# Sorting the edge list on chip by ranks and permutation matmuls, in 60 half-destination buckets, in place of indirect DMAs

### What does this kernel compute?

```python
def rgcn_conv(h, src, dst, edge_type, w_rel, w_root, bias):
    num_nodes = h.shape[0]
    xw = jnp.einsum('nd,rde->rne', h, w_rel)
    msg = xw[edge_type, src]
    onehot = jax.nn.one_hot(edge_type, NUM_REL, dtype=h.dtype)
    count = jax.ops.segment_sum(onehot, dst, num_segments=num_nodes)
    inv = jnp.where(count > 0, 1.0 / jnp.maximum(count, 1.0), 0.0)
    msg = msg * inv[dst, edge_type][:, None]
    agg = jax.ops.segment_sum(msg, dst, num_segments=num_nodes)
    return agg + h @ w_root + bias
...
h = jnp.concatenate([layernorm(x), node_emb[node_type]], axis=-1)   # 1250 x 896
h = jax.nn.relu(rgcn_conv(h, ..., w_rel1, w_root1, b1))   # NUM_REL = 3
h = jax.nn.relu(rgcn_conv(h, ..., w_rel2, w_root2, b2))
h = jax.nn.relu(rgcn_conv(h, ..., w_rel3, w_root3, b3))
x = x + h
```

### What does the change do?

The 320 indirect DMAs, the padded slot table in DRAM and the load of the sorted list are gone. Edges are put into 60 buckets (relation, source tile, half of the destinations). Masks, a matmul that counts them by column, a scan along the columns and two small matmuls give each bucket's first slot; 60 pairs of matmuls, six after each node tile of the first early product, give each edge its slot, which VectorE selects by mask. Then, between the node tiles of the other seven early products, each of the 320 columns of edges is spread to its place by two accumulating matmuls with one-hot matrices that VectorE writes (slot tile, 373 columns; slot lane times destination and times source). The one-hots of the adjacency are 625 instead of 1,250 columns wide, in a ring of six instead of units of three tiles, and each bucket fills two PSUM banks instead of three. GpSimd splits all the early weights. The embedding rows are written while GpSimd computes the reciprocal root, and the normalised tiles are passed on one by one.

```diff
@@ -41,16 +41,18 @@
 PACKED_OVER = 4
 SPREAD = ((0, 112), (112, TP))
 PARTS = 16 * len(SPREAD)
-UNIT = 3
+HALF = N // 2
+HALVES = 2 * NBUCKET
+RING = 6
+PERM = 5
+BANKS2 = ((0, 512), (512, HALF - 512))
 
 
 def build(nc, a, out):
     E = a["src"].shape[0]
     EJ = E // EP
 
-    UNITS = E // (UNIT * 128) + NBUCKET + 1
-    ETILES = UNIT * UNITS
-    PAD_EDGE = (N + 50) * 128 + 127
+    ETILES = E // 128 + HALVES + 1
 
     ctx = ExitStack()
...
@@ -141,8 +143,8 @@
         onehot = ExitStack()
         iota_n = sb("iota_n", [128, N], F16, onehot)
         sorted_f = sb("sorted_f", [128, 2, ETILES], F32, onehot)
-        oh_dst = sb("oh_dst", [128, UNIT, N], F16, onehot)
-        oh_src = sb("oh_src", [128, UNIT, TP], F16, onehot)
+        oh_dst = sb("oh_dst", [128, RING, HALF + 1], F16, onehot)
+        oh_src = sb("oh_src", [128, RING, TP + 1], F16, onehot)
         zeros = sb("zeros", [128, 512], F16, onehot)
...
-        addr = sb("addr", [128, EJ], U32, edge)
-        pad_fill = sb("pad_fill", [128, ETILES], I32, edge)
-        sorted_p = sb("sorted_p", [128, ETILES], I32, edge)
-        sorted_i = sb("sorted_i", [128, 2, ETILES], I32, edge)
         pad_records = [sb(f"pad_records{i}", [128, cols, 4], F32, edge) for i, cols in enumerate(TABLE_COLS.values())]
+        lane_f = sb("lane_f", [128, EJ], F32, edge)
+        tile_f = sb("tile_f", [128, EJ], F32, edge)
+        dst1 = sb("dst1", [128, EJ], F32, edge)
+        src1 = sb("src1", [128, EJ], F32, edge)
+        perm_tile = sb("perm_tile", [128, PERM, ETILES + 1], F16, edge)
+        perm_dst = sb("perm_dst", [128, PERM, 128], F16, edge)
+        perm_src = sb("perm_src", [128, PERM, 128], F16, edge)
         early = ExitStack()
...
@@ -307,6 +308,13 @@
                 aggregation = r is not None and when == "late"
                 if product or aggregation:
                     yield n, c, r, g, product, aggregation, ahead and r is not None
+
+        def early_columns(n, m):
+
+            if n < 7:
+                return range(PERM * (NT * (n - 1) + m), PERM * (NT * (n - 1) + m + 1))
+            first = 6 * NT * PERM
+            return range(first + (EJ - first) * m // NT, first + (EJ - first) * (m + 1) // NT)
 
         def early_back_rows(z):
 
...
@@ -424,15 +431,8 @@
                 pool.wait_ge(sem("variance"), 1 + powers(tag))
                 pool.tensor_tensor(t[:TP, :], t[:TP, :], minus_half[:TP, :], ALU.pow).then_inc(sem("rstd_ready"), 1)
 
-            split_to(1)
-            pool.wait_ge(sem("padded"), 48)
-            pool.wait_ge(sem("addr_ready"), 1)
-            for j in range(EJ):
-                if j == 30:
-                    power("n0", rstd)
-                pool.indirect_dma_start(edge_dram[:, :], bass.IndirectOffsetOnAxis(ap=addr[:EP, j:j + 1], axis=0),
-                                        packed[:EP, j:j + 1], None).then_inc(sem("scattered"), 16)
-            split[0] = FIRST_LATE
+            split_to(0)
+            power("n0", rstd)
             split_to(FIRST_LATE + 1)
             power("deg", dinv)
             split_to(first_part - 1)
...
@@ -556,9 +555,7 @@
                     done = NT * (6 * L + z)
                     if stored and when == "early":
                         if z == 0:
-                            early_split(2)
-                        if z + 1 < 2 * NREL:
-                            early_split(3 + z)
+                            act.wait_ge(sem("slots_ready"), 1)
                         if c:
                             act.wait_ge(sem(f"early_out{r}"), EARLY_STORES)
                     elif stored:
...
@@ -584,29 +581,28 @@
                     else:
                         load_back(z)
 
-            def early_split(g):
-
-                _, k, n, _, _ = pieces[g]
-                act.wait_ge(sem("w_in"), 16 * (g + 1))
-                act.wait_ge(sem(pieces[g - 2][3]), pieces[g - 2][4])
-                act.activation(whi[:, g % 2, 0:k * n], wraw[:, 0:k * n], ACT.Copy).then_inc(sem("w_high"), 1)
-
             act.wait_ge(sem("h0_ready"), 1)
             spread(act, lambda lo, hi: bias_b[lo:hi, 0:896], all_rows(a["b1"]), "bias_in")
             transposed("t0", 7, ACT.Copy)
             relational(0, "early")
-            act.wait_ge(sem("scattered"), 16 * EJ)
-            act.dma_start(sorted_p[:, :], edge_dram.rearrange("(p t) o -> p (t o)", p=128)).then_inc(sem("sorted_in"), 16)
-            for r in range(NREL):
+            for r in range(2):
                 act.wait_ge(sem(f"early_out{r}"), 2 * EARLY_STORES)
-            act.nop().then_inc(sem("adj_free"), 2)
+            act.nop().then_inc(sem("adj_free"), 4)
             act.wait_ge(sem("y_full"), 8 * NT)
             load_back(0)
-            with act.Fori(0, NBUCKET // 2) as bh:
-                for u in range(2):
-                    act.wait_ge(sem("adj_full"), 2 * bh + u + 1)
-                    act.activation(row(adj, 2 * bh + u, 0, N), ps[:TP, 3 * u:3 * u + 3, :].rearrange("p a b -> p (a b)")[:, :N],
-                                   ACT.Copy).then_inc(sem("adj_free"), 1)
+
+            def adjacency(first, last):
+
+                with act.Fori(first, last) as bq:
+                    for q in range(4):
+                        act.wait_ge(sem("adj_full"), 4 * bq + q + 1)
+                        act.activation(row(adj, 2 * bq + q // 2, HALF * (q % 2), HALF * (q % 2 + 1)),
+                                       ps[:TP, 2 * q:2 * q + 2, :].rearrange("p a b -> p (a b)")[:, :HALF],
+                                       ACT.Copy).then_inc(sem("adj_free"), 1)
+
+            adjacency(0, 9)
+            act.wait_ge(sem("early_out2"), 2 * EARLY_STORES)
+            adjacency(9, NBUCKET // 2)
             relational(0)
             for L in (1, 2):
...
@@ -808,65 +804,72 @@
 
 
             dve.memset(zeros[:, :], 0.0)
-            dve.memset(ones16[:, :], 1.0)
-            dve.memset(slot[:EP, :], 0.0)
+            dve.memset(slot[:EP, :, :], 0.0)
+            dve.memset(cum[:, 0:1], 0.0)
             dve.wait_ge(sem("iota_ready"), 4)
-            for c in range(1, 3):
-                dve.tensor_scalar(pidx[:, c:c + 1], pidx[:, 0:1], float(128 * c), None, ALU.add)
             then(dve.tensor_scalar(ident[:, :], iota_n[:, :128], pidx[:, 0:1], None, ALU.is_equal))
             dve.memset(one_of[:, :], 1.0)
             dve.tensor_scalar(ident16[:, :], iota_n[:, :128], pidx[:, 0:1], None, ALU.is_equal)
-            dve.tensor_scalar(before[:, :], iota_n[:, :128], pidx[:, 0:1], None, ALU.is_gt)
-
-            dve.tensor_scalar(below[:, 0, :128], iota_n[:, :128], pidx[:, 0:1], None, ALU.is_gt)
-            for c in range(3):
-                dve.tensor_scalar(below[:, 1 + c, :], iota_n[:, :EJ], pidx[:, c:c + 1], None, ALU.is_gt)
+            dve.tensor_scalar(pick_col[:, :], iota_n[:, :184], 60.0, None, ALU.is_equal)
+            then(dve.tensor_scalar(before[:, :], iota_n[:, :128], pidx[:, 0:1], None, ALU.is_gt))
+            dve.scalar_tensor_tensor(pick_col[:, :], iota_n[:, :184], 124.0, pick_col[:, :], ALU.is_equal, ALU.add)
+            dve.scalar_tensor_tensor(pick_row[:, :], ident16[:, 0:64], 128.0, ident16[:, 64:128], ALU.mult, ALU.add)
+            for c in range(2):
+                dve.tensor_copy(earlier[:, 64 * c:64 * c + 64], before[:, 0:64])
+
             dve.wait_ge(sem("edges_in"), 3 * PARTS)
-            then(dve.tensor_scalar(src_tile[:EP, :], e_src[:EP, :], float(TP), None, ALU.is_ge))
-            for k in range(2, NT):
-                then(dve.scalar_tensor_tensor(src_tile[:EP, :], e_src[:EP, :], float(TP * k), src_tile[:EP, :],
-                                              ALU.is_ge, ALU.add))
-            dve.scalar_tensor_tensor(bucket[:EP, :], e_typ[:EP, :], float(NT), src_tile[:EP, :], ALU.mult, ALU.add)
-            then(dve.scalar_tensor_tensor(src_loc[:EP, :], src_tile[:EP, :], float(-TP), e_src[:EP, :], ALU.mult, ALU.add))
-
-            then(dve.scalar_tensor_tensor(packed_f[:EP, :], e_dst[:EP, :], 128.0, src_loc[:EP, :], ALU.mult, ALU.add))
-            dve.tensor_copy(packed[:EP, :], packed_f[:EP, :])
-            for b in range(NBUCKET):
-                ins = dve.tensor_scalar(mask[:EP, b, :], bucket[:EP, :], float(b), None, ALU.is_equal)
-            then(ins)
-            then(dve.tensor_reduce(tiles_f[:EP, :], mask[:EP, :, :], AX_X, ALU.add))
-            signal(dve.tensor_copy(row_cnt[:EP, :], tiles_f[:EP, :]), "row_counts", 1)
+            dve.tensor_scalar(second_half[:EP, :], e_dst[:EP, :], float(HALF), None, ALU.is_ge)
+            then(dve.tensor_scalar(src_tile[:EP, 0, :], e_src[:EP, :], 8389.0, None, ALU.mult))
+            then(dve.tensor_scalar(src_tile[:EP, 1, :], src_tile[:EP, 0, :], 20, None, ALU.arith_shift_right))
+            then(dve.scalar_tensor_tensor(kind[:EP, :], e_typ[:EP, :], float(NT), src_tile[:EP, 1, :], ALU.mult, ALU.add))
+            then(dve.scalar_tensor_tensor(bucket[:EP, :], kind[:EP, :], 2.0, second_half[:EP, :], ALU.mult, ALU.add))
```

(306 more changed lines are left out.)

51 lines of the change are left out of this document (24 added, 27 removed).

### What did one profiled run look like?

One profiled execution on the slowest core, in us unless ns is written; L12 is line 12 of the kernel. 1 busy time (PEld: TensorE's weight loads), 2 busy tenths in 40 slices (PEclk: granted clock), 3 DMA queues, 4 the chain that ended last, 5 costly groups with the idle time before them and its releaser, 6 DMA issues. The chain is left out here.

```text
span 3946.0 us, 67119 instructions
## 1 busy us (share of the span) xinstructions
PE 3088.5 (78%) x22117; PEld 2317.9 (59%) x22118; DVE 1732.4 (44%) x3349; ACT 828.9 (21%) x1590; POOL 813.5 (21%) x561
## 2 busy tenths in 40 slices
PE   4399946999999999999994573937877887763885
PEld 2266633556778888788884462825654665553663
DVE  8322206882121111211117544174676676667354
ACT  0101100110000000100001341002543654352451
POOL 2777772000001110011105322101000000002221
PEclk9999977999999999999996695968877988885896
DMA  3013322001200000000001453010000000003455
GB/s 98 6 34 79 77 47 53 0 0 46 68 4 28 28 15 23 16 24 24 24 21 42 145 194 77 20 51 20 1 12 13 1 13 13 13 9 115 137 180 165
DMA packets 89769, 190.92 MB, mean 48 GB/s; under 512 B 18772, under 2 KB 60226, under 8 KB 86656
## 3 DMA queue, kind: packets, MB, share of 16 engines
q1 hardware_dynamic: 53594, 94.85, 7.7%
q10 hardware_dynamic: 17662, 58.56, 5.7%
q0 software_dynamic: 18400, 36.02, 3.6%
HBM read 142.38 MB, written 46.62 MB: 48 GB/s over the span
## 5 line engine op out<-in xcount | busy, mean ns | idle before, releaser
L1388 PE MATMUL ps<-whi,hT_hi 128*125 128x384 f16 (+1 forms) x1840 | 623.7, 339 | 51.4 <-DVE early_lo L974 21.0
L1389 PE MATMUL ps<-wlo,hT_hi 128*125 128x384 f16 (+1 forms) x1840 | 622.4, 338 | 0.0
L1390 PE MATMUL ps<-whi,hT_lo 128*125 128x384 f16 (+1 forms) x1840 | 621.5, 338 | 0.0
L1452 PE MATMUL ps<-y_hi,adj 125*125 125x384 f16 (+1 forms) x1500 | 496.3, 332 | 20.4 <-DVE y_lo L974 20.4
L1453 PE MATMUL ps<-y_lo,adj 125*125 125x384 f16 (+1 forms) x1500 | 495.7, 331 | 0.0
L417 POOL CAST whi<-wraw 128x2304 f16<-128x2304 f32 (+4 forms) x34 | 68.2, 2007 | 1867.0 <-PE ps L1390 1755.6
L433 POOL DMA_INDIRECT edge_slots<-packed,addr x320 | 393.9, 1231 | 161.2 <-issue 118.8
L985 DVE SCALAR_TENSOR_TENSOR acc<-ps,inv_cnt,acc 125x384 f32 (+1 forms) x180 | 115.1, 639 | 521.7 <-PE ps L1453 521.7
L1388 PEld LDWEIGHTS ps<-whi,hT_hi 128*125 x1840 | 254.6, 138 | 120.4 <-issue 55.3
L1390 PEld LDWEIGHTS ps<-whi,hT_lo 128*125 x1840 | 254.6, 138 | 66.0
L1389 PEld LDWEIGHTS ps<-wlo,hT_hi 128*125 x1840 | 254.8, 138 | 64.7
(11 more groups left out here) (277 smaller groups left out, 6059.1 us busy)
## 6 DMA issues: line engine op xcount, KB each, us to landing
wraw<-in_rel SPq DMA_DIRECT2D x6, 1568.0 KB, 7.1
wraw<-in_wi SPq DMA_DIRECT2D x8, 1152.0 KB, 5.6
w_raw<-in_wo SPq DMA_DIRECT2D x8, 1152.0 KB, 8.2
wraw<-in_w SPq DMA_DIRECT2D x8, 1152.0 KB, 5.7
w_raw<-in_w SPq DMA_DIRECT2D x8, 1152.0 KB, 8.4
wraw<-in_rel SPq DMA_DIRECT2D x6, 1344.0 KB, 6.2
wraw<-in_rel SPq DMA_DIRECT2D x6, 1152.0 KB, 5.5
token_rows<-packed_rows SPq DMA_DIRECT2D x20, 336.0 KB
```

The lines of the kernel that those rows point to most:

```text
L1388: pe.matmul(p, xh, wh, start=first, stop=False)
L1389: pe.matmul(p, xh, wl, start=False, stop=False)
L1390: return pe.matmul(p, xl, wh, start=False, stop=last)
L1452: pe.matmul(ps[:TP, 2 + u, 0:Oc], x, ys_hi[:TP, s, 0:Oc], start=(s == 0), stop=False)
```

### What were the times without the change?

| | |
|---|---|
| time, median of 3 runs | 3949.82 us (3947.07 to 3950.27) |
| profiled execution | 3947.82 us, span 3946.0 us |
| TensorE busy | 3088.5 us (78%) |
| VectorE busy | 1732.4 us (44%) |
| ScalarE busy | 828.9 us (21%) |
| GpSimd busy | 813.5 us (21%) |
| mean granted TensorE clock | 0.88 of full speed |

### Did it help?

The edit cost 0.87% of the run time.

The changed kernel takes 3983.42 us (median of four, 3981.46 to 3989.06) against 3950.05 us: ratio 1.0087, 95% interval [1.0071, 1.0103]. It is 33 us slower; 139 us less was forecast.

What follows compares the result with a forecast made beforehand. Everything behind the adjacency, finished at about 905 us, was taken to wait for it, with VectorE setting the adjacency's pace. 3950 - 66 (earlier end of products) - 73 (shorter adjacency) = 3811 us, between 3745 and 3885.

Steps and rivals of the forecast that it cites:

- The sort: Before the adjacency: without two VectorE waits, early products start near 95 us and end near 556, not 622; 66 us saved.
- 97 net for ranks and permutations: Between early products: permutation matmuls at most 115 us, rank matmuls 19, counted as 97 net with weight waits that go.
- The rival that the prediction named: Between early products: permutation one-hots not hidden behind TensorE, adding 275 us, kernel about 4144 us; chance of slower 0.04.
- the step that failed: Adjacency stage: VectorE sets the pace, one-hot pair 0.66 us at most, about 351 tiles in 210 us; 73 us saved.

### Why was the prediction wrong?

**The main cause.** The adjacency of the changed kernel takes 374 us instead of 283 because its loops on TensorE and VectorE make a turn for every 128 edges (one tile) and compute the ring slot at run time. With that control work a tile takes 0.87 to 0.91 us on TensorE and 0.82 us on VectorE, and VectorE stands 1.98 and 0.97 us by turns from one bucket to the next, while its two instructions for a tile, back to back, take 0.46 us. With six tiles to a turn and constant slots, and all else of the change kept (buckets rounded up to six tiles, 360 in place of 351), the adjacency took 212 us and the kernel 3818.8 us, 165 us less than the change and 131 less than the kernel before.

**The sort: right in its total, in part by luck.** The prediction let the products start at 95 us and end at 556, for 66 us saved. They started at 75 and ended at 553, so two errors cancel: the start came 20 us sooner, and the products took 478 us where 461 were counted (364, and 97 net for ranks and permutations). In the trace of the kernel before they run from 178 to 535, 357 us and not 364, so what was put between them cost 121. The new sort alone, with buckets and loops as before, took 3888.9 us, 61 us less than before.

**The rival that the prediction named: it did not happen.** The permutation one-hots were to hide behind the products or cost 275 us. Their three instructions average 0.345, 0.417 and 0.310 us, 1.07 where 0.86 was estimated, but TensorE's matmuls waited for them 28 us in all, by the waits of the changed kernel from 80 to 555 us:

```profile
PE ps L1410 <- DVE perm_src L869: 28.3, 8, 6.0
```

**The adjacency: the step that failed.** "For 625 columns ... a pair 0.66 at most, less with the overlap of a longer ring. About 351 tiles and 90 register loads come to 210 us." The instructions were sized well: 0.26 + 0.38 us, and back to back 0.46 us per tile. The bound was wrong, because it took the loop around them to be free: the stage took 374 us, and these 164 us more are nearly all of the 172 by which the time missed the forecast. In the kernel before, with three tiles to a turn and constant slots, the loop cost little: VectorE stood 49.5 us in front of its one-hots, in the change 180.1. The diff shows both things that end this, the loop over single tiles and `t % RING`, and the sum had no term for them. With loops that keep the control small the 210 us came out as 212, and the kernel's time as 3818.8 us where 3811 was forecast: the forecast fits a kernel that differs from the change in the form of two loops. That the 210 fits so well is no test of its parts, which the prediction didn't give; there they were 360 tiles of 0.46 us, 165 us, and 46 us of standing, mostly at bucket changes.

**Which part of the loop.** With run-time slots (in a ring of five instead of six) but six tiles to a turn the kernel took 3887.2 us: 68 us of the 165 came with the run-time slots, 96 with the turn for every tile. Of the 68, about 45 are time that VectorE stands (90.4 us against 45.8), mostly at bucket changes; why a run-time slot costs that much there was not shown. With only TensorE's loop mended the kernel took 3972.2 us, since VectorE's loop is nearly as long; a mend on one engine would have looked like no mend. That run was expected at 3905 to 3935 us; what the expectation lacked was the 1.98 or 0.97 us that VectorE stands at each of the 60 bucket changes, about 1.2 us more on average than between two tiles, some 70 us in all.

**Not the clock.** TensorE's granted clock is 0.50, 1.2 GHz, through the adjacency of the change, and it is tempting to blame it: the kernel before had 1.00 there. But with matmuls of 128 columns instead of 625 for a tile TensorE still took 0.87 to 0.91 us per tile, and the adjacency 382 us. With six tiles to a turn and constant slots the clock was 0.93 to 0.97, in windows of 50 us from 600 to 750 us, after the same hand-over. With only TensorE's loop mended the clock rose to 1.00 after the hand-over and then stayed at 0.50, while TensorE waited for VectorE. So the low clock came with a TensorE that is made to wait, by its own loop or by VectorE's; the hand-over did not set it. The Trainium skill, in "TensorE: Matmul & The Clock Gate" (What's actually happening), says that the default state is throttled and activity releases the throttle; these rows agree, 0.50 with the slow loop and 0.97 with the fast one. What the half clock costs a loop that isn't held up so, short stretches of the run with six tiles to a turn and constant slots show: a tile took TensorE 0.53 us at clock 0.50, against 0.46 us for VectorE's part of it. Held through all 351 tiles that would be some 25 us, an estimate from these two numbers, and not 165. The slow loop itself was never seen at full clock, so what share of its 0.87 us the clock has is not shown.

### What carries over to other kernels?

When a change narrows the work of an item, look at the loop around it: items per turn, and which addresses are computed at run time, on every engine that runs the loop. Read the price in the gaps that end with "issue", and check a gap that names another engine against that engine's own waits; round the items up to a fixed unit where that is cheap; here nine more tiles at 0.46 us, about 4 us, bought 165. A time per item that doesn't move when its data shrink, as the 0.87 us here with a fifth of the columns, points to control, whatever the clock beside it says.
